# A selective-scan stage with three of sixteen drives made from turned tiles, and its last unit on the same division of work

### Which function is being tuned?

```python
def _mamba_dir(x, W_in, conv_w, conv_b, W_x, W_dt, b_dt, A_log, D, W_out):
    xz = x @ W_in                                   # B=4, L=1024, D_INNER=128
    xp, z = (xz[..., :D_INNER], xz[..., D_INNER:])
    xc = silu(xprev * conv_w[:, 0] + xp * conv_w[:, 1] + conv_b)
    xdb = xc @ W_x                                  # DT_RANK 8, D_STATE 16
    dt = softplus(dt_r @ W_dt + b_dt)
    A = -exp(A_log)
    def step(h, inp):                               # over 1024 positions
        dA = exp(dt_t[:, :, None] * A)
        h = dA * h + (dt_t * x_t)[:, :, None] * B_t[:, None, :]
        y = einsum('bds,bs->bd', h, C_t)
        return (h, y)
    y = (ys + D * xc) * silu(z)
    return y @ W_out
# y = _mamba_dir(xs, forward) + _mamba_dir(xs[:, ::-1], backward)[:, ::-1]
# x = silu(groupnorm(y)) + x
# t = t + attention(layernorm(t));  t = t + stu(layernorm(t))
```

### What was edited?

In every unit the drives of states 3, 7 and 10 are made another way. TensorE turns the kept dt·x tile and the B rows once a unit, ScalarE copies them out (`dtx_t`, `b_t`), ScalarE then scales each of eight 128x128 blocks by a column of B (eight small activations), and eight transposes write the drive into `ps_d`. GpSimd's drives fall from five a unit to four (states 2, 6, 9, 15), and the order of B loads follows. The skip term D·xc is written into `ps_y` by ScalarE in place of a matmul, and the ReLU of the softplus is written in place in `ps_w`, so that one more pair of matmuls is left out. There is one `xc` tile for both directions. The last unit uses GpSimd for states 2, 6 and 9 and turned drives for 3, 7 and 10. In it ScalarE takes the square, the product with the reciprocal deviation and the copies of q and k from VectorE, `split_k` comes before the last two scans, and the value product before the last sums.

```diff
-POOL_STATES = (2, 3, 6, 9, 15)
-WIDE_SHARED = POOL_STATES[1:4]
-DRIVE_OF = {2: 0, 3: 1, 6: 0, 9: 1, 15: 0}
+POOL_STATES = (2, 6, 9, 15)
+TURNED_STATES = (3, 7, 10)
+WIDE_SHARED = POOL_STATES[0:3]
+DRIVE_OF = {2: 0, 6: 1, 9: 0, 15: 1}
...
-        LAST_SHARE = POOL_STATES[2:3]
+        LAST_SHARE = WIDE_SHARED
+        LAST_TURNED = TURNED_STATES
...
+                def turn_dtx(u):
+                    def turn(half):
+                        for t in range(half * SPANS, (half + 1) * SPANS):
+                            mm = nc.tensor.transpose(ps_w[:, t * 128:(t + 1) * 128], dtx[:, t * 128:(t + 1) * 128], ident[:, :])
+                        mm.then_inc(dtx_turned, 1)
+                    pe.wait_ge(dtx_kept, u + 1)
+                    turn(1)
+                    for t in range(TILES):
+                        mm = nc.tensor.transpose(ps_w[:, t * C:(t + 1) * C], dt_low[BC_ROW:, t * 128:(t + 1) * 128],
+                                                 ident[BC_ROW:, BC_ROW:])
+                    mm.then_inc(dtx_turned, 1)
+                    pe.wait_ge(dtx_t_ready, 3 * u + 2)
+                    turn(0)
+                def turn_drive(u, s, last=False):
+                    scanned(u, s - 2)
+                    for half in range(2):
+                        pe.wait_ge(drive_t_ready, 2 * turned_before(u, s, last) + half + 1)
+                        for t in range(half * SPANS, (half + 1) * SPANS):
+                            mm = nc.tensor.transpose(ps_d[:, t * 128:(t + 1) * 128], drive_t[:, t, :], ident[:, :])
+                    mm.then_inc(drive_turned, 1)
...
+                def skip_in(u, i, taken=0):
+                    at_least(act, gated_ready, u)
+                    at_least(act, g.mixed_ready, taken)
+                    nc.scalar.activation(ps_y[:, :], xc[:, :], ACT.Copy, scale=cols[i][:, 1:2]).then_inc(skip_ready, 1)
...
+                def scale_drive(u, s, last=False):
+                    act.wait_ge(dtx_t_ready, 3 * u + 3)
+                    at_least(act, drive_turned, turned_before(u, s, last))
+                    for t in range(TILES):
+                        part = nc.scalar.activation(drive_t[:, t, :], dtx_t[:, t, :], ACT.Copy, scale=b_t[:, t, s:s + 1])
+                        if t % SPANS == SPANS - 1:
+                            part.then_inc(drive_t_ready, 1)
...
-                            if s in shared(final) and s in WIDE_SHARED:
-                                drive_step(u, s + 1, final)
-                            elif s not in shared(final) and not (s - 1 in shared(final) and s - 1 in WIDE_SHARED):
-                                drive_step(u, s, final)
+                            if s not in shared(final) + turned(final):
+                                drive_step(b, i, s, last)
...
-                first_attention = {4: center_x, 6: norm_x, 13: split_q}
+                first_attention = {3: center_x, 4: spread_x, 11: split_q, 14: split_k}
```

More of the change, by code:

```diff
@@ L187, in norm_silu @@
                          bias=g.gn[:, 5:6]).then_inc(g.act_ready, 1)
[L190 to L207, removed]
+TOKEN_NORM = 4
 def mamba_stage(nc, ins, a, g, e, x1):
@@ L249, in mamba_stage @@
         soft = sb("soft", [D, L])
-        rectified = sb("rectified", [D, L])
+        dtx_t = sb("dtx_t", [128, TILES, D])
+        drive_t = sb("drive_t", [128, TILES, D])
+        b_t = sb("b_t", [128, TILES, N])
         minus_ident = sb("minus_ident", [128, 128])
-        skip = [sb(f"skip_{d}", [D, D]) for d in DIRS]
         one_plus = a.late[:, 0:L]
@@ L297, in mamba_stage, with wide, turned, decayed_before @@
         AHEAD = 2
-        LAST_SHARE = POOL_STATES[2:3]
+        LAST_SHARE = WIDE_SHARED
+        LAST_TURNED = TURNED_STATES
         def shared(last):
             return LAST_SHARE if last else POOL_STATES
+        def wide(last):
+            return WIDE_SHARED
+        def turned(last):
+            return LAST_TURNED if last else TURNED_STATES
         def driven_before(u, s, last=False):
+            return (N - SHARE - TURNED) * u + s - sum(p < s for p in shared(last) + turned(last))
+        def decayed_before(u, s, last=False):
             return (N - SHARE) * u + s - sum(p < s for p in shared(last))
@@ L307, in shared_before, with turned_before, spread_order, b_slot @@
             return SHARE * u + sum(p < s for p in shared(last))
+        def turned_before(u, s, last=False):
+            return TURNED * u + sum(p < s for p in turned(last))
+        def spread_order(last):
+            return [(i, s) for i in range(2) for s in range(N) if s not in turned(last and i == 1)]
+        SLOT_ORDER = (0, 1, 2, 3) * 2 + (0, 1, 2) + (0, 1, 2, 3) * 3 + (0, 1, 2)
+        def b_slot(i, s, last):
+            at = spread_order(last).index((i, s))
+            return SLOT_ORDER[at] if at < len(SLOT_ORDER) else at - len(SLOT_ORDER)
+        def b_loads(b, i, s, last):
+            slot = b_slot(i, s, last)
+            rank = sum(b_slot(j, p, last) == slot for j, p in spread_order(last) if (j, p) < (i, s))
+            return 16 * (b * SLOT_ORDER.count(slot) + rank + 1)
         def own_states(last):
@@ L468, in batch @@
                                 nc.gpsimd.memset(a.v_one[:, :, C:C + 1], 1.0).then_inc(a.zeros, 1)
-                            if i == 1 and last and s == 5:
+                            if i == 1 and last and s == 4:
                                 pool.wait_ge(ln_step, TOKEN_NORM)
@@ L507, in low_rank @@
                     for h, out in enumerate(halves(ps_w)):
-                        mm = nc.tensor.matmul(out[0:DT_ROW + R, :], w_x[i], halves(xc[i])[h], start=True, stop=True)
+                        mm = nc.tensor.matmul(out[0:DT_ROW + R, :], w_x[i], halves(xc)[h], start=True, stop=True)
                     mm.then_inc(xdb_ready, 1)
@@ L538, in add_logarithm @@
                     pe.wait_ge(ln_ready, u + 1)
-                    add_part(ident, dt[i], stop=True).then_inc(dt_summed, 1)
-                def skip_in(u, i):
-                    at_least(pe, gated_ready, u)
-                    for h, out in enumerate(halves(ps_y)):
[L545 to L552, removed]
+                    add_part(ident, dt[i]).then_inc(dt_summed, 1)
@@ new lines, in square, with norm_x, last_unit @@
+                def square():
+                    act.wait_ge(ln_step, 2)
+                    nc.scalar.activation(sq, cen, ACT.Square).then_inc(ln_sq, 1)
+                def norm_x():
+                    act.wait_ge(ln_rstd, 1)
+                    for t in range(TILES):
+                        part = nc.scalar.activation(xn[:, t, :], cen[:, t, :], ACT.Copy, scale=a.small[:, 2, t:t + 1])
+                    part.then_inc(xn_ready, 1)
+                def last_unit(u, i, s):
+                    own = {0: (3, 4), 1: (5,), 2: (7,), 4: (8,), 7: (10,), 8: (11,), 9: (12,), 10: (13,), 12: (14,), 13: (15,)}
+                    if s == 0:
+                        shared_decay_of(u, i, LAST_SHARE[0], dtx_t_ready, 3 * u + 3, True)
+                    if s == 2:
+                        skip_in(u, i)
+                        scale_drive(u, LAST_TURNED[1], True)
+                        take_tokens()
+                        shared_decay_of(u, i, LAST_SHARE[1], tok_ready, 1, True)
+                    if s == 3:
+                        square()
+                        norm_silu(nc, act, g, B - 2)
+                        nc.scalar.preload_act_table_set("natural_log_exp_and_others")
+                    if s == 5:
+                        norm_x()
+                        scale_drive(u, LAST_TURNED[2], True)
+                    if s == 6:
+                        act.wait_ge(xnt_psum, 1)
+                        nc.scalar.activation(xn_t, ps_w[0:C, :], ACT.Copy).then_inc(xnt_ready, 1)
+                        shared_decay_of(u, i, LAST_SHARE[2], xnt_ready, 1, True)
+                    for state in own.get(s, ()):
+                        decay_of(u, i, state, True)
+                    if s == 11:
+                        act.wait_ge(q_psum, 1)
+                        nc.scalar.activation(a.q_parts[:, :], ps_w[:, :], ACT.Copy,
+                                             scale=float(C) ** -0.5).then_inc(q_high_ready, 1)
+                    if s == 12:
+                        act.wait_ge(q_high_ready, 1)
+                        nc.scalar.activation(a.q_row[0:C, :], a.q_parts[0:C, :].bitcast(F32), ACT.Copy).then_inc(q_high_ready, 1)
+                    if s == 14:
+                        act.wait_ge(k_psum, 1)
+                        nc.scalar.activation(a.k_high[:, :], ps_w[:, :], ACT.Copy).then_inc(k_high_ready, 1)
+                    if s == 15:
+                        act.wait_ge(k_ready, 1)
+                        nc.scalar.activation(a.k_one[0:C, :], a.k_low[0:C, :].bitcast(F32), ACT.Copy).then_inc(k_high_ready, 1)
@@ L790, in batch @@
                                         norm_take(b - 1)
+                                        skip_in(u, i, taken=b)
```

(8 more changed lines are left out.)

222 lines of the change are left out of this document (128 added, 94 removed).

### What does the profiler show before the change?

The page is one execution under the profiler, slowest core; times in us unless marked ns, Lnnn a source line. Parts: engine busy times, 40 slices in busy tenths (PEclk is TensorE's granted clock), DMA queues, the critical chain, the costliest instruction groups (busy, mean ns, idle before and its releaser), DMA issues. The chain is left out here.

```text
span 943.8 us, 10168 instructions
## 1 busy us (share of the span) xinstructions
PE 829.2 (88%) x2974; PEld 487.8 (52%) x2974; DVE 711.9 (75%) x767; ACT 508.9 (54%) x702; POOL 549.7 (58%) x373
## 2 busy tenths in 40 slices
PE   5579897979899898985587899989999999999997
PEld 1224342433333333332134554548888888888886
DVE  1999999999999999999965445655666655566655
ACT  4645666556566566643315456555555554555554
POOL 4678989999998998976736965303222121222120
PEclk9799999999999999997987999999999999999999
DMA  7959897889969898896609800001433433233433
GB/s 177 335 211 331 312 334 276 339 285 330 324 255 367 312 321 307 288 325 230 209 0 134 162 0 1 1 1 46 134 106 117 134 94 130 90 105 118 134 96 82
DMA packets 75924, 178.22 MB, mean 189 GB/s; under 512 B 24578, under 2 KB 25620, under 8 KB 75876
## 3 DMA queue, kind: packets, MB, share of 16 engines
q1 hardware_dynamic: 75892, 177.85, 57.8%
HBM read 175.57 MB, written 2.26 MB: 188 GB/s over the span
## 5 line engine op out<-in xcount | busy, mean ns | idle before, releaser
L455 POOL TENSOR_TENSOR prod<-hidden,c_wide 128x1024 f32<-128x1024 f32 x128 | 300.2, 2358 | 64.1 <-DVE hidden L888 60.4
L551 PE MATMUL ps_y<-prod,ident 128*128 128x512 f32 x512 | 242.7, 618 | 31.7 <-POOL prod L455 31.5
L888 DVE TENSOR_TENSOR_SCAN hidden<-decay,ps_d 128x1024 f32<-128x1024 f32 x92 | 209.9, 2282 | 8.3
L1923 PE MATMUL ps_conv<-hankel,u_high 128*128 128x512 f32 (+1 forms) x768 | 215.3, 361 | 0.0
L551 PEld LDWEIGHTS ps_y<-prod,ident 128*128 128x128 f32 x512 | 98.1, 197 | 172.0 <-issue 116.7
L1923 PEld LDWEIGHTS ps_conv<-hankel,u_high 128*128 128x128 f32 x768 | 138.6, 189 | 25.5 <-DVE u_t L1786 0.2
L1923 PE MATMUL ps_conv<-hankel,u_low 128*128 128x512 f32 (+1 forms) x384 | 138.1, 360 | 0.0
L2040 DVE TENSOR_TENSOR stack<-ps_conv,stack 64x512 fp32r<-64x512 f32 x128 | 88.3, 690 | 62.0 <-ACT stack L2007 59.6
L1751 POOL CAST block_mix<-even 128x256 fp32r (+1 forms) x32 | 12.7, 398 | 208.5 <-PE sums L1792 208.5
L2040 DVE TENSOR_TENSOR qk<-ps_conv,qk 64x512 fp32r<-64x512 f32 x128 | 88.3, 690 | 50.2 <-ACT qk L2007 47.5
L874 DVE TENSOR_TENSOR ps_d<-ps_x,b_wide 128x1024 f32<-128x1024 f32 x92 | 113.4, 1232 | 4.6
(11 more groups left out here) (283 smaller groups left out, 1154.5 us busy)
## 6 DMA issues: line engine op xcount, KB each, us to landing
b_wide<-bc_rows SPq DMA_DIRECT2D x128, 512.0 KB, 5.6
c_wide<-bc_rows SPq DMA_DIRECT2D x128, 512.0 KB, 5.3
hankel<-filters SPq DMA_DIRECT2D x32, 1026.0 KB, 5.2
plus<-in_M_phi_plus SPq DMA_DIRECT2D x2, 1024.0 KB, 12.8
minus<-in_M_phi_minus SPq DMA_DIRECT2D x2, 1024.0 KB, 18.0
x_pair<-in_x SPq DMA_DIRECT2D x2, 768.0 KB, 8.2
bc_rows<-mixed_and_low SPq DMA_DIRECT2D x8, 128.0 KB, 4.7
out<-plus SPq DMA_DIRECT2D x8, 128.0 KB, 3.6
```

What stands on the lines that cost most here:

```text
L455: nc.gpsimd.tensor_tensor(prod[k % PAIR][:, :], hidden[k % DEEP][:, :], c_wide[s % BC_DEEP][:, :], ALU.mult).then_inc(prod_ready, 1)
L551: mm = nc.tensor.matmul(out, ident[:, :], halves(prod[k % PAIR])[h], start=False, stop=(k % N == N - 1))
L888: nc.vector.tensor_tensor_scan(hidden[k % DEEP][:, order], left[:, order], right[:, order], 0.0, ALU.mult, ALU.add).then_inc(hidden_ready, 1)
L1923: mm = nc.tensor.matmul(out, pairs[q][wp][:, 2 * delta + source, :], rows, start=(delta == 0 and term == 0), stop=(delta == 2 * half + 1 a ...
```

### What were the times without the change?

| what | value |
| --- | --- |
| time, median of three runs | 945.99 us (944.32 to 949.4) |
| profiled execution, its own time | 945.53 us |
| its span | 943.8 us |
| VectorE busy in the span | 711.9 us (75%) |
| TensorE matmul busy | 829.2 us (88%) |
| GpSimd busy | 549.7 us (58%) |
| ScalarE busy | 508.9 us (54%) |
| mean granted TensorE clock | 0.957 of full speed |

### What did the forecast say?

VectorE was taken to bound the scan stage; removing its drives and last-unit operations would net about 30 us, less about 9 us of new waits, leaving 21 us and 925 us, range 914 to 939.

### What happened to the run time?

New time over old: 0.9869, so faster.

| | before | changed |
| --- | --- | --- |
| median time, us | 945.73 (4 runs) | 932.43 (4 runs) |
| profiled execution, its time and span, us | 945.53, 943.8 | 934.62, 932.8 |
| ratio to before, 95% interval | | 0.9869 [0.9843, 0.9894] |

The changed kernel is 13.3 us (1.3%) faster. The time lies inside the predicted range of 914 to 939 us, 7 us above the predicted 925; of the predicted gain of 21 us about two thirds came.

The account below looks back on a forecast made before the run.

Parts of the forecast that it names:

- VectorE sets the pace: Middle of the scan stage: VectorE, busy 55.94 of 58 us, bounds it, so removing its operations shortens the stage.
- GpSimd lose a product a unit: Scan stage: GpSimd loses one product a unit, so it doesn't become the limit.
- The turned and re-shared drives: Scan stage: VectorE makes 19 fewer drives, at 1.23 us plus about 0.1 us gap each, saving some 25 us.
- The waits: Scan stage: new VectorE waits of 1 to 1.5 us a unit, about 9 us in all.
- ScalarE's cost: Each unit: 24 small activations at roughly 0.2 us add 7 to 8 us, bringing ScalarE to about 45 of 55 us.
- the even units' chain ahead of state 7: Even units: ScalarE's norm copy, skip copy, Silu, table load, sixth decay and eight scalings precede state 7's scan, almost no room.
- The last unit: VectorE loses norm product (2.83 us, wait 0.61), q copy (1.68) and square (about 0.7); k copy gives nothing.
- The sum: Scan stage: drives and last-unit operations removed from VectorE, less about 1.2 us for k's split, net about 30 us.
- The way to the other side: Each unit: ScalarE's queue becomes the limit, waits 4 us or more, gain used up, about 952 us; slower 0.06.

### Why the direction and the mechanism were right, and where the size was off

**What happened.** The change took 25.7 us of work from VectorE in the scan stage (441.06 to 415.31 us) and turned 20 us of it into waits (1.8 to 21.7 us). The last scan ended 8.6 us earlier in the traces, 7.7 us of it from the last unit, and the time fell by 13.3 us (945.7 to 932.4). The main cause of the shortfall is the order of the work, above all on ScalarE: the same work in another order (three of ScalarE's operations earlier, and in the first unit one of TensorE's projections later) took 924.2 us, with 9.3 us of waits. That is 22 us faster than the kernel before, where 21 were forecast, and VectorE's work was the same (415.2 us).

**VectorE sets the pace: right.** The prediction priced a removed drive at its 1.23 us and a gap, 1.3 us. Cutting 16 drives of the kernel before to 8 columns, with nothing put on any other engine, took out 1.06 us each and made it 13 us faster, 0.8 us a drive (0.5 to 1.1): VectorE then waited 3.7 us for spread rows of B and 1.0 us for GpSimd's drives. In the profile of before GpSimd is busy 53.2 of 58 us beside VectorE's 55.9. But these two are not what held the changed kernel back: there GpSimd's work in the stage fell too (389.5 to 378.2 us), fewer rows are loaded (the DMA engines were busy 0.75 of the stage, before 0.82), and the re-ordered kernel got its 22 us past both. (The prediction has GpSimd lose a product a unit; it loses a drive in seven units and gains two in the last.)

**The turned and re-shared drives: the waits were mis-sized.** 25 us less 9 us of waits were expected of them, 16 us net. With the last unit's square, norm product and copies of q and k given back to VectorE, the changed kernel took 942.7 us, 4 us less than the kernel before (1 to 6 by the interval of the ratio). That is what 19 drives fewer brought, together with the skip and ReLU moves; part of it is hidden by the k copy, 1.8 us, which stood ahead of the last scan there. Counted the other way round, from the kernel before with those four moved (941.3 us) to the changed kernel, it is 7 to 9 us. Either way it is about half of the 16 or less. Returning 8 drives to VectorE cost 3 us or less. The waits were put at 1 to 1.5 us a unit and measured 2.7 (before, 0.2).

**ScalarE's cost: estimated too low.** The prediction had 0.2 us for a scaled 128-wide block, by proportion from 1.14 us for 1024 elements with something added. It is 0.30 us from one to the next (2.43 us for eight). That makes 2.5 us a unit more than was priced; ScalarE's work rose by 10 us a unit and not by 7 to 8. Two 512-wide scalings in place of eight, 1.33 us a drive, took 25 us from ScalarE in the stage and 8.4 us from the time (924.1 us). ScalarE is not full, at 341 of 449 us; it is late at certain places, behind what stands ahead in its queue. The Trainium skill, page Perfetto Trace Analysis, section DVE / Act Engine Instruction, says that on this chip each ScalarE or VectorE instruction on SBUF pays a fixed bubble, so that small operands suffer most; by that rule the trace agrees, with 0.30 us for 128 columns against 1.14 us for eight times as many.

**The place of the waits: partly named.** The prediction named the even units' chain ahead of state 7. In even units that wait was only 0.4 to 0.6 us. The larger ones stood elsewhere: 3.1 and 1.3 us in the first unit, where the decay of state 2 came behind the next unit's projection; 1.0 to 1.2 us at states 6 and 7 of odd units; 0.8 to 1.2 us at state 11 of even units, where the DMA queue had waited 10.2 us for ScalarE's squares, against 1.4 us before; and 3.4 us at the start of unit 5. The work in another order took the decay of state 2 first in the first unit, the scaling for state 7 earlier in odd units and the squares earlier in even ones. The decay alone took 932.9 us and the scaling alone 930.6, which is not clear of the changed kernel. The earlier squares alone took 924.6 and 925.0 us in two executions, one of which was profiled and had no wait at state 11, and 931.3 to 931.9 in four. So the squares can bring most of it by themselves, and with all three moved all five executions were at 923.7 to 925.3. That a wait taken away comes back at the next hand-over is argued from the traces and not shown.

**The last unit: right for the kernel before, too small for the changed one.** The sum gave the square, the norm product with its wait and the q copy 5.8 us, and nothing for the k copy. Moved alone on the kernel before, the four gave 3.6 to 5.5 us; given back to VectorE in the changed kernel they cost 9 to 10 us. There the k copy stood ahead of the last scan (1.83 us), and the q copy took 3.46 us and not 1.68. The whole last unit became 7.7 us shorter, with five drives fewer as well; the sum had some 11 us for it.

**The way to the other side** was ScalarE's queue eating the whole gain, at 4 us or more a unit. That mechanism is at work: of the 21.7 us of waits 13.3 end with an operation of ScalarE, and all together are 2.7 us a unit. It ate a good part of the gain and not the whole. That the time came inside the range owes something to luck, since too little was allowed for the waits, and the waits moved between units from trace to trace.

### What carries over to other kernels?

Before pricing work taken from the bounding engine at its full duration, ask who arrives next; here 17 us of work left out for free brought 13 us, and 25.7 us of it paid for on a third engine also brought 13. A half-idle engine that works in order can still be the one that is late: write down what stands ahead of each hand-over, and count the DMA queue among those that wait. After such a move, re-order before adding more of it: here the same work in another order brought another 8 to 10 us, against 13 for the whole change.

### What did the runs show of the hardware?

Where TensorE's granted clock was low at the hand-over between two units, the last sums were late. At the start of unit 5 in the changed kernel TensorE had idled 2.82 us for GpSimd's product, and the granted clock was 0.74 of full speed over the next 13 us, parts of it at the lower level of 1.2 GHz; at the start of unit 6 it was 1.00. From the windows view and TensorE's timeline of the changed kernel:

```profile
299.00:312.00 13.00, 11.87 (x34) 6.24 (x35) 9.37 (x6) 7.70 (x16) 12.27 (x6) 0.74 0.93 321
353.00:366.00 13.00, 11.14 (x44) 5.50 (x42) 12.55 (x8) 10.56 (x18) 11.33 (x6) 1.00 0.88 322
```

```profile
299.76 2.48 PE L588 MATMUL ps_y<-prod,ident 128*128 128x512 f32 x4 [2.82 <-POOL prod L476]
302.04 1.06 PE L561 MATMUL ps_w<-ident,dtx 128*128 128x128 f32 x4
303.03 1.11 PE L567 MATMUL ps_w<-ident,mixed_and_low 64*128 64x64 f32 x8
304.51 1.12 PE L561 MATMUL ps_w<-ident,dtx 128*128 128x128 f32 x4 [0.37 <-ACT b_t L791]
305.42 3.14 PE L588 MATMUL ps_y<-prod,ident 128*128 128x512 f32 x4
...
356.47 0.66 PE L561 MATMUL ps_w<-ident,dtx 128*128 128x128 f32 x4 [0.32 <-ACT dtx L779]
357.05 0.71 PE L567 MATMUL ps_w<-ident,mixed_and_low 64*128 64x64 f32 x8
358.16 0.66 PE L561 MATMUL ps_w<-ident,dtx 128*128 128x128 f32 x4 [0.40 <-ACT b_t L791]
358.65 1.88 PE L588 MATMUL ps_y<-prod,ident 128*128 128x512 f32 x4
```

The turn took 1.06 to 1.12 us a group in place of 0.66 to 0.71, and VectorE waited 3.36 us for the last sums. Over the eleven traces of kernels with turned drives there were nine such waits of 0.7 to 3.4 us, at the start of units 3, 5 or 7, and at all nine the granted clock in the 12 us around it was 0.58 to 0.86; where it was 0.96 or more none exceeded 0.2 us. A low clock didn't always bring a wait: in a second trace of the changed kernel it was 0.86 at the start of unit 7, and VectorE didn't wait. Here TensorE had been idle for GpSimd's late product before the clock was low, and that product delays the sums by itself; the rows don't separate the two. All this is a coincidence of rows and no experiment. That it is why changes of 2 to 3 us in one place did not appear in the time is not shown.

Some VectorE operations in the last unit end with GpSimd's and not by their own length. In the changed kernel one on 128x8 elements (a multiply and an add for the variance) started at 433.71 us and took 1.84 us, where the same shape took 0.17 us in the kernel before, with GpSimd idle. It ends at 435.55, and GpSimd's product that was running ends at 435.53. The Trainium skill, page SBUF — State Buffer, section Who interferes with whom, has a VectorE operation in a two-port mode and GpSimd lock each other out for a whole instruction; by that rule the trace agrees.

The q copy shows it too. It took 1.68 us in the kernel before and 3.46 us with the last unit's operations given back to VectorE, and each time it ended 0.55 to 0.60 us after the product that GpSimd was making. GpSimd's rows beside the two copies, kernel before first:

```profile
471.21 2.34 POOL L455 TENSOR_TENSOR prod<-hidden,c_wide 128x1024 f32<-128x1024 f32 x1 [1.32 <-DVE hidden L888]
```

```profile
456.32 6.96 POOL L476 TENSOR_TENSOR prod<-hidden,c_wide 128x1024 f32<-128x1024 f32 x3
```

So the durations that the forecast took from the last unit of the kernel before are partly waits. The norm product took 2.83 us there and also ended 0.55 us after a product of GpSimd. With the operations given back it took 0.89 us, and it was GpSimd's two products beside it that took 5.12 us, where two took 4.66 us elsewhere. In these rows an operation that meets GpSimd has no fixed price, and what moving it saves depends on when it starts.
